# Two 8-wide attentions: head scores on 64-row halves, four score banks, steps of two units

### Which function is being tuned?

```
q, k, v  = norm(x) @ Wq + bq, ctx @ Wk + bk, ctx @ Wv + bv     # 16 heads x 8
s[b, h]  = q[b, h] @ k[b, h].T / sqrt(8)  (+ rel_bias[h] and the key mask in L1)
x       += gate * (softmax(s) @ v @ Wo + bo)
x       += gate * experts(norm(x))
```

### What was edited?

Only `attention8` is changed in what runs; an unused function behind it is deleted.

- A step p now holds two units, 2p and 2p+1. The units are cut differently: one takes heads of quadrants 0 and 1 (rows 0 to 63), the other heads of quadrants 2 and 3 (rows 64 to 127). The score products read 64 rows each and alternate between the halves, each half into its own bank.
- There are four score banks in place of two, and scores are issued three steps ahead of the turns. Probability and minimum buffers go from four to eight.
- The two value banks become one; the bank shared by values and output projection and the routing bank become one bank `ob` for output and routing, while V is projected into the bank of Q and K.
- Q is copied twice with a mask over all 128 rows (two copies of 128x512) in place of four copies of 32x512 into a zeroed tile, so GpSimd no longer zeroes that tile.
- The order of turns, values, scores and the other work inside a step, and the constants that place it, are new.

The core of the diff; in the three loops over p only the new lines are shown:

```diff
-    NQ = GB * NR
+    NP = GB * 2
+    NQ = 2 * NP
     WIN = 32
     AT = WIN - DK
     SPAN = AT + WIN
     SCALE = float(DK) ** -0.5
     TINY = 1e-30
-
-    STATS, APPLY, NORM, QUERIES, KEYS, VALUES = 1, 2, 4, 6, 8, 12
-    OUT, ADD = 3, 5
-    RT = dict(stats=6, apply=8, turn=9, logits=10, choose=11, exp=12, rank=12, weigh=12, place=13, wt=14, bias=15,
-              add=15)
+    KEEP = 8
+    AHEAD = 3
+
+    STATS, APPLY, NORM, QUERIES, KEYS, VALUES = 0, 1, 1, 2, 3, 6
+    OUT, ADD = 1, 2
+    RT = dict(stats=2, apply=3, turn=3, logits=4, choose=5, exp=5, rank=5, weigh=6, place=6, wt=6, bias=7, add=7)
...
-        sc = [ps(f"scores{i}") for i in range(2)]
+        sc = [ps(f"scores{i}") for i in range(4)]
         pt = ps("turned")
-        po = [ps(f"pv{i}") for i in range(2)]
-        va = ps("va")
-        rt = ps("route")
-        QT = sb("QT", [P, UN, NR, W])
+        po = ps("pv")
+        ob = ps("out")
+        QT = sb("QT", [P, UN, 2, W])
         Kx = sb("Kx", [P, UN, NR, W])
 
         Vx = sb("Vx", [P, UN, GB, HEADS, SPAN])
         Ox = sb("Ox", [P, UN, GB, SPAN])
-        bqs = sb("bqs", [P, 1])
+        qmask = sb("qmask", [P, 2])
+        bqs = sb("bqs", [P, 2])
         bks = sb("bks", [P, NR])
-        prob = sb("prob", [P, 4, W])
+        prob = sb("prob", [P, KEEP, W])
         probT = sb("probT", [P, 4, W])
-        mn = sb("mn", [P, 4, NR])
+        mn = sb("mn", [P, KEEP, NR])
...
-                nc.gpsimd.memset(QT[:, :, :, :], 0.0).then_inc(zeros_set.sem, 1)
...
+                def scores(t, u, p, begun):
+
+                    b, rr = p // 2, p % 2
+                    if b == 0:
+                        pe.wait_ge(k_copied.sem, k_copied.at(t, rr + 1))
+                    if p == 0 and mask_row is not None:
+                        pe.wait_ge(mask_ready.sem, mask_ready.at(t))
                     if begun and rel_bias is not None:
-                        pe.wait_ge(biased.sem, biased.at(t, q - 1))
+                        pe.wait_ge(biased.sem, biased.at(t, 2 * p - 2))
                     elif begun:
-                        pe.wait_ge(exp_done.sem, exp_done.at(t, q - 1))
-                    bank = sc[q % 2]
+                        pe.wait_ge(exp_done.sem, exp_done.at(t, 2 * p - 2))
                     tile = slice(b * P, (b + 1) * P)
+                    banks = [sc[(2 * p + f) % 4] for f in range(2)]
                     if mask_row is not None:
-                        nc.tensor.matmul(bank[:, :], pick[:, u, :],
-                                         c.masks[:, tile].unsqueeze(1).to_broadcast([P, NR, P]),
-                                         start=True, stop=False, skip_group_check=True)
-                    for j in range(NR):
-                        ins = nc.tensor.matmul(bank[:, j * P:(j + 1) * P], QT[:, u, j, tile], Kx[:, u, r, tile],
-                                               start=mask_row is None, stop=True, skip_group_check=mask_row is not None)
+                        for bank in banks:
+                            nc.tensor.matmul(bank[:, :], pick[:, u, :],
+                                             c.masks[:, tile].unsqueeze(1).to_broadcast([P, NR, P]),
+                                             start=True, stop=False, skip_group_check=True)
+                    for s in range(2):
+                        for k in range(2):
+                            cols = slice((2 * s + k) * P, (2 * s + k + 1) * P)
+                            for f in range(2):
+                                half = slice(f * 2 * WIN, (f + 1) * 2 * WIN)
+                                ins = nc.tensor.matmul(banks[f][:, cols], QT[half, u, s, tile],
+                                                       Kx[half, u, 2 * rr + k, tile], start=mask_row is None, stop=True,
+                                                       skip_group_check=mask_row is not None)
                     ins.then_inc(scores_ready.sem, 1)
...
+                def pv(t, u, p, first):
+                    b, rr = p // 2, p % 2
+                    pe.wait_ge(turned_used.sem, turned_used.at(t, 2 * p + 2))
+                    if rr == 0 and (b >= 1 or not first):
+                        pe.wait_ge(tile_out.sem, tile_out.at(t, b))
+                    for k in range(2):
+                        r = 2 * rr + k
+                        window = slice(AT - DK * r, SPAN - DK * r)
+                        for part in range(2):
+                            for j in range(NR):
+                                values = Vx[:, u, b, NR * j + r, window] if part == 0 else Ox[:, u, b, window]
+                                i = 2 * (j % 2) + k
+                                ins = nc.tensor.matmul(po[WIN * j:WIN * (j + 1), part * P:(part + 1) * P], values,
+                                                       probT[:, (2 * p + j // 2) % 4, i * P:(i + 1) * P],
+                                                       start=r + part == 0, stop=r == NR - 1, skip_group_check=True)
+                    if rr == 1:
...
+                def project_out(t, u, first=False):
+                    if not first:
+                        pe.wait_ge(route.bias_added.sem, route.bias_added.at(t, 0))
...
+                    for p in range(NP):
+                        turn_probs(t, 2 * p, first)
+                        if p >= 1:
+                            pv(t, u, p - 1, first)
+                        elif not first:
+                            pv(t - 1, 1 - u, NP - 1, False)
+                        turn_probs(t, 2 * p + 1, first)
+                        if p == RT["bias"] and not first:
+                            route_step(t - 1, 1 - u, p)
+                        if p + AHEAD < NP:
+                            scores(t, u, p + AHEAD, True)
                         elif not last:
+                            scores(t + 1, 1 - u, p + AHEAD - NP, True)
+                        if p == OUT and not first:
+                            project_out(t - 1, 1 - u)
+                        if p == NORM and not last:
                             nx.turn_pe(nc, pe, t + 1, pj, c.ident[:, :])
+                        if p == QUERIES and not last:
                             project_q(t + 1, 1 - u)
+                        if p == KEYS and not last:
                             project_k(t + 1, 1 - u)
+                        if p == VALUES and not last:
+                            project_v(t + 1, 1 - u)
+                        if p != RT["bias"] and not first:
+                            route_step(t - 1, 1 - u, p)
...
+                        copy_turned(t, 2 * p)
+                        if p == NORM + 1 and not last:
                             copy_norm(t + 1, 1 - u)
                         if not first:
+                            route_step(t - 1, p)
+                        for half in range(2):
+                            q = 2 * p + 4 + half
+                            if q < NQ:
+                                exp(t, q)
+                            elif not last:
+                                exp(t + 1, q - NQ)
+                            if half == 0:
+                                copy_turned(t, 2 * p + 1)
+                        for rr in range(2):
+                            if p == KEYS + 1 + rr and not last:
+                                copy_k(t + 1, 1 - u, rr)
...
-                    for j in range(NR):
-                        quadrant = slice(WIN * j, WIN * (j + 1))
-                        ins = nc.vector.tensor_scalar(QT[quadrant, u, j, :], pj[quadrant, :], -SCALE, bqs[quadrant, :],
+                    for s in range(2):
+                        ins = nc.vector.tensor_scalar(QT[:, u, s, :], pj[:, :], qmask[:, s:s + 1], bqs[:, s:s + 1],
                                                       ALU.mult, ALU.add)
...
+                        for q in range(2 * p + 4, 2 * p + 6):
+                            if q < NQ:
+                                least(t, q)
+                            elif not last:
+                                least(t + 1, q - NQ)
+                        if p == 0 and not first:
                             finish_tile(t - 1, 1 - u, GB - 1)
+                        if p > 0 and p % 2 == 0:
+                            finish_tile(t, u, p // 2 - 1)
+                        if p == STATS and not last:
+                            nx.stats_dve(nc, dve, t + 1, x_tile)
+                        if p == APPLY and not last:
+                            nx.apply_dve(nc, dve, t + 1, x_tile)
+                        if p == ADD and not first:
                             update_x(t - 1)
+                        if p == QUERIES + 1 and not last:
                             copy_q(t + 1, 1 - u)
+                        if p == VALUES + 1 and not last:
                             take_values(t + 1, 1 - u)
                         if not first:
+                            route_step(t - 1, 1 - u, p)
```

(123 more changed lines are left out.)

398 lines of the change are left out of this document (43 added, 355 removed).

### Where does the old version spend its time?

How to read it: one execution, slowest core, us unless ns; L and a number is a source line. 1 busy time by engine, 2 the same in 40 slices (tenths; PEclk the granted TensorE clock), 3 DMA queues, 4 the chain that set the end, 5 groups by cost and what they waited for, 6 DMA issues and landing times. The chain is left out here.

```text
span 3018.9 us, 59944 instructions
## 1 busy us (share of the span) xinstructions
PE 2546.5 (84%) x20879; PEld 2053.2 (68%) x20898; DVE 1868.7 (62%) x5220; ACT 1624.7 (54%) x4751; POOL 555.6 (18%) x553
## 2 busy tenths in 40 slices
PE   6999999557888883899929999999999933999957
PEld 4777777335767772799917777777777722877846
DVE  4777777896676663344416656665665697565644
ACT  4666666455655551344405565555556553767731
POOL 0000000001222334111145123212300001011115
PEclk9999999657999996899969999999999955999979
DMA  5333454000000000777644112213100000000025
GB/s 226 144 144 144 184 211 172 15 0 15 21 21 24 27 23 32 238 216 217 205 137 103 56 25 78 74 29 115 15 1 1 1 0 7 9 24 24 17 71 179
DMA packets 111812, 244.74 MB, mean 81 GB/s; under 512 B 14849, under 2 KB 53536, under 8 KB 111404
## 3 DMA queue, kind: packets, MB, share of 16 engines
q1 hardware_dynamic: 82204, 206.16, 19.4%
q0 software_dynamic: 29328, 34.77, 4.7%
HBM read 97.08 MB, written 144.70 MB: 80 GB/s over the span
## 5 line engine op out<-in xcount | busy, mean ns | idle before, releaser
L925 DVE COPY L_uT<-L_pv 128x256 f32<-128x256 f32 (+1 forms) x384 | 197.1, 513 | 199.6 <-PE L_pv L741 199.1
L729 PEld LDWEIGHTS L_turned<-ident,L_prob 128*128 128x128 f32 x1536 | 185.5, 141 | 185.5 <-issue 170.2
L1519 PE MATMUL L_scores<-L_Kx,L_QT 128*128 128x128 f32 x2048 | 291.8, 288 | 9.9 <-issue 6.0
L1519 PEld LDWEIGHTS L_scores<-L_Kx,L_QT 128*128 128x128 f32 x2048 | 274.2, 201 | 26.3 <-issue 13.4
L756 PE MATMUL L_acc<-L_vo,L_uT 128*128 128x128 f32 x2048 | 290.5, 276 | 0.1
L704 PE MATMUL L_proj<-L_kvT,near 128*128 128x512 f32 x512 | 275.0, 619 | 4.3 <-ACT L_QT L847 2.1
L863 ACT COPY L_probT<-L_turned 128x512 f32<-128x512 f32 x384 | 225.5, 587 | 97.2 <-PE L_turned L729 97.1
L920 DVE TENSOR_TENSOR L_prob<-L_prob,L_rs 128x512 f32<-128x512 f32 x384 | 265.7, 692 | 13.2
L756 PEld LDWEIGHTS L_acc<-L_vo,L_uT 128*128 128x128 f32 x2048 | 258.2, 192 | 12.5 <-issue 12.1
L913 DVE TENSOR_REDUCE L_mn<-L_scores 128x2 f32<-128x512 f32 x256 | 175.6, 686 | 143.6 <-PE L_scores L718 143.6
L857 ACT ACTIVATE L_prob<-L_scores,L_mn 128x256 f32<-128x256 f32 x512 | 241.0, 483 | 12.5 <-DVE L_mn L913 12.5
(11 more groups left out here) (386 smaller groups left out, 5255.1 us busy)
## 6 DMA issues: line engine op xcount, KB each, us to landing
moe_rows_out<-zeros SPq DMA_DIRECT2D x8, 5376.0 KB, 27.7
moe_rows_in<-zeros SPq DMA_DIRECT2D x8, 4608.0 KB, 15.5
top_rows_in<-zeros SPq DMA_DIRECT2D x8, 4352.0 KB, 14.9
L1f_w_up<-in_L_w SPq DMA_DIRECT2D x79, 256.0 KB, 3.0
L1f_w_dn<-in_L_w SPq DMA_DIRECT2D x79, 256.0 KB, 3.5
L1f_xs<-moe_rows_in SPq DMA_DIRECT2D x79, 144.0 KB, 2.1
moe_rows_out<-L1f_ys POOLq DMA_DIRECT2D x79, 128.0 KB, 3.4
L3f_xs<-top_rows_in SPq DMA_DIRECT2D x23, 272.0 KB, 2.9
```

Of the source, the lines that this page charges most:

```text
L729: ins = nc.tensor.transpose(pt[:, i * P:(i + 1) * P], prob[:, q % 4, i * P:(i + 1) * P], c.ident[:, :])
L925: nc.vector.tensor_copy(uT[:, q % 4, :, :].rearrange("p b k -> p (b k)"), po[:, 0:TU * P])\
L1519: ins = nc.tensor.matmul(bank[:, j * P:(j + 1) * P], QT[:, u, j, tile], Kx[:, u, r, tile], start=mask_row is None, stop=True, skip_group_c ...
```

### How long did it take before?

| What | us |
| --- | --- |
| median of 3 runs | 3018.83 |
| the profiled execution's own time | 3020.56 |
| its span in the trace | 3018.9 |
| PE busy in the span | 2546.5 (84%) |
| PE weight loads (PEld) busy | 2053.2 (68%) |
| VectorE (DVE) busy | 1868.7 (62%) |
| ScalarE (ACT) busy | 1624.7 (54%) |
| GpSimd (POOL) busy | 555.6 (18%) |

### What was expected?

TensorE was taken to bound layer 3's 8-wide attention, a loop through GpSimd layer 1's. 3018.8 - 60 (layer 3) - 18 (layer 1) gave about 2941 us; predicted 2942 us, range 2908 to 2985.

### Did it help?

Run time went down by 3.2%.

The changed kernel took 2923.09 us (median of 4 runs, 2921.07 to 2923.74), against 3019.27 us for the kernel before on the same chip: a ratio of 0.9681, 95% interval 0.9664 to 0.9697, 96.2 us less. The profiled execution took 2923.32 us, its span is 2921.5 us.

What follows compares the result with a forecast made beforehand.

Steps and rivals of the forecast that it cites:

- both terms of the sum: The two 8-wide attentions: 60 us less in layer 3 and 18 us less in layer 1, taken from 3018.8 us.
- Layer 3, forecast 60 us less: Layer 3's 8-wide attention, bounded by TensorE: overlapping halves make 61 us over 64 steps, about 60 us expected to arrive.
- 0.96 us a step: TensorE's scores in layer 3: two units cost 1.16 instead of 2.12 us, 0.96 us less per step.
- TensorE's freed time would arrive whole: Layer 3: TensorE left with about 255 us, still over ScalarE's 235; about 60 us expected to arrive.
- Layer 1, forecast 18 to 20 us less: Layer 1's 8-wide attention: seven loops through GpSimd, some 3 us less each, about 20 us; the sum counts 18.
- the 28 us put down for the stretch from normalization to placement: Layer 1's loop: 10 units left of 11 at 2.85 us each, so 31.3 us becomes 28, 50.3 a group.
- 429/8 = 53.6 us: Layer 1: length of an old group, set by a loop through GpSimd.
- Masked Q copies are small, and I count nothing for them.: Both 8-wide attentions: masked Q copies and the omitted memset are small, counted as nothing.
- The rest of PE's gain becomes a longer wait for POOL.: Layer 1: 61 us come off TensorE, but only about 20 us are gained; the rest becomes waiting for GpSimd.
- The other side, new waits from the single banks,: Both attentions: halves do not overlap, single banks add waits; 2 us more per group, 3050 us; slower by over 0.2%: 0.08.

### Why the time came out so, point by point

The time, 2923 us, lies 19 us under the forecast of 2942 us and inside its range. That it came so close is luck: both terms of the sum missed, in opposite directions, layer 3 by 35 us too much and layer 1 by some 47 too little.

**The main cause.** No single part brings the 96 us. The largest is the overlap of the two 64-row halves on TensorE: with each step's products of one half issued before those of the other, and nothing else changed, the kernel took 2976.2 us, 53 of the 96 us back, some 24 in each of the two attentions. The same edit with every engine one step less ahead cost 40 us (2920.4 to 2960.7); most of the difference lies in two groups of layer 3 in which TensorE stands still for a while. The second is the masked Q copy: with four copies of 32 rows put back alone it took 2959.5 us, 36 us back. The third is the place of the routing: moving it one unit nearer and V's copy behind the placement, in the kernel before and alone, gave 15 us (3002.9 us). These come from different kernels and need not add up exactly; they make 104, or 91 with the 40 us. What the four score banks and the new order inside a step bring by themselves is not shown. Issuing scores three steps ahead rather than two brought nothing that was measured (2920.4 us with every engine one step less ahead).

**Layer 3, forecast 60 us less, measured 25.5.** The mechanism was right: the halves overlap and TensorE sets this layer; in groups of it where TensorE never stands still, the time went from 40.2 to 36.0 us, and to 38.6 with the halves one after the other. The size was not. The forecast took 0.96 us a step from the durations of the batches (1.06 + 1.06 - 1.16). Counted from start to next start in those groups, the new price was right, 1.16 us, but two old batches held TensorE for 1.91 us and not 2.12, since a batch's duration runs on under the next one: 0.75 us a step. And 0.22 us a step came back, over half of it behind the value products, where TensorE now waits for ScalarE to empty the one bank of turned probabilities. So the sentence that TensorE's freed time would arrive whole failed too: 0.52 us a step arrived, 4.2 a group. Two of the five groups in the middle gained less, 1.9 us on average: in them TensorE stands still for about 3 us, in both kernels, and behind it the granted clock fell to 1.2 GHz for 3.4 us twice before and for 10.2 and 3.4 us after. What it stands still for stays open.

**Layer 1, forecast 18 to 20 us less, measured 66.7.** The loop was read rightly: GpSimd's scatters stand between one group's placement and the next normalization, and sending them a group later took a further 34 us off the changed kernel (2888.9 us). Its new length came out as forecast, 50.3 and 50.8 us, though in part by luck: the 28 us put down for the stretch from normalization to placement met the 28.2 measured, but they were worked down from 31.3 us for the old stretch, which took 37.3. What failed is its old length: 429/8 = 53.6 us, the whole stretch divided by eight. The first groups and the last run without the loop and are shorter, and the loop's groups took 59.9 us. So the gain of a loop was 9.1 us and not 3. In that loop VectorE's work from normalization to placement fell from 29.1 to 24.7 us and its waits there from 8.2 to 3.5 us; 1.7 us of the waits are the overlap's. The groups outside the loop, for which nothing was counted, gave the rest, some 20 us; with the halves one after the other 15 of these go.

**"Masked Q copies are small, and I count nothing for them."** Wrong: they lie on VectorE's part of that loop and, in both layers, between two projections of TensorE that use one bank. Put back into the new order, four copies are 1.7 us more per group on VectorE and cost 36 us in all, the memset of the tile included. In the old order TensorE waited for them only ahead of each layer's first group (6.5 us over both layers), where the second projection stood two units behind the first. So they may be worth that much only together with the new order; masked copies in the old one were not tried.

**"The rest of PE's gain becomes a longer wait for POOL."** Right in direction: TensorE's wait for the normalization behind GpSimd's scatters grew from 18.0 to 27.1 us in five groups. With the scatters sent a group later the old group fell by 3.4 us and the new one by 7.3, but the runs of the old kernel so changed lie up to 21 us apart, and in the new one some of the 7.3 may be the granted clock, which rose from 0.92 to 0.98.

**The other side, new waits from the single banks,** hardly came true: TensorE waits for the bank of the projections, behind the Q copies, 4.7 us in five groups of layer 1 and 2.5 in layer 3, and in these groups not at all for the banks of values, output and routing. The larger new wait in layer 3, 6.9 us in five groups, is for the bank of turned probabilities, which was single in the kernel before too.

### What carries over to other kernels?

Take the price of a TensorE batch from its start to the next batch's start, not from its duration, and the length of a loop from one event to the same event a turn later, not from a stretch divided by its number of groups. Compare groups of one kind: here a mean of five hid two groups with a standstill, and made two kernels look alike (42.0 us) whose other groups differ by 1.6 us. Where a loop passes through several engines in order (scatter, normalization, scores, placement), an operation that stands between its two ends is paid in full as long as that loop sets the time, and moving one behind the end is as good as making it faster: 2.8 us less of VectorE's work between normalization and placement, by order alone, gave 3.0 us a group. When lists of several engines are written for the same look-ahead, move them together.

### What was not expected of the hardware?

- Two 64-row halves gain most when they alternate: the same sixteen float32 records of 128 columns held TensorE for 1.09 us in turn and for 1.64 us one half after the other, against 1.89 us for the two full-height batches of the old order.
- A VectorE copy of 32 partitions by 512 took 746 ns and one of 128 partitions by 512 took 803 ns on average, so two masked copies of everything (1.52 us) are cheaper than four of a quarter each (3.02 us).
- One list out of step by one place, with the same work, took the kernel from 2923 to 3315 us.
- TensorE stood still for about 3 us in two of five groups of layer 3, before and after the change, with nothing in the trace that it waited for, and the granted clock then fell to 1.2 GHz: sixteen score records that take 1.16 us took 2.08.
